# A five-part tower on eight cores: the second block's queries computed once and laid out by transfers inside SBUF

## The chip, the cores and the metric

The kernel runs on the eight cores of one Trainium2 chip. The cores share nothing while it runs: each takes 4 of the 32 batches. The metric is the device time of one execution in microseconds (us), that is, of its slowest core. The engines of a core are called as the profile calls them: PE (TensorE, the matmuls), DVE (VectorE), ACT (ScalarE), POOL (GpSimd) and SP (SyncE, which issues all transfers here).

## What is computed

Per batch a sequence of 367 rows of 128 goes through a convolution, a one-head attention, an expert layer, an eight-head attention and a routed expert layer, each added to its input. The change touches the eight-head attention, cut here to what matters (8 heads of 16 columns):

```python
qkv = x @ qkv_w.T + qkv_b                 # x: layer-normed rows
qkv = qkv.reshape(b, s, h, 3, c)          # h = 8 heads, c = 16
q, k, v = (qkv[..., 0, :], qkv[..., 1, :], qkv[..., 2, :])
scores = jnp.einsum('bshc,bthc->bhst', q, k) * factor
attn = jax.nn.softmax(scores, axis=-1)
ctx = jnp.einsum('bhst,bthc->bshc', attn, v).reshape(b, s, d)
return ctx @ out_w.T + out_b
```

## The kernel before

**Blocks and lanes.** A batch runs through three streams of steps: a (convolution, first attention, expert layer), b (eight-head attention) and c (routed experts). Steps are named like b0.qk1: stream, batch, step. Two lanes hold the buffers of a and b, so batches 0 and 1 run side by side, then 2 and 3; c0 runs beside a2 and a3, c1 beside b2 and b3, and c2 and c3 at the end. The 367 rows of a batch are held as columns, padded to 372, in 3 chunks of 124.

**Order.** For each of PE, DVE, ACT and POOL the table ORDER lists the steps of all batches in the order in which the engine goes through them (lines 90 to 209). An engine takes its list strictly in order; semaphores between the engines do the rest. SP has no list: after the loads it waits for each batch's result and stores it (lines 571 to 594).

**Precision.** Matmuls of 372 columns run in float32r, a rounded float32. Where more precision is wanted, an operand is split into a rounded high half and a low half that holds the rest, and a product is made of three matmuls (mm3, lines 705 to 709). Query and key get theirs through stacking: the 128 partitions of a tile are for one pair of heads 2 x 4 blocks of 16, and one matmul over all 128 sums high x high, low x high and high x low.

**Block b, by steps.**
- b.turn1 (PE, ACT, DVE): the normed rows are transposed; ACT makes the rounded copy XHb and a plain copy for the values (lines 1173 and 1174), DVE the rest XLb (line 1437).
- b.qk0 to b.qk3, each also with /k: for each of four pairs of heads PE makes one product for Q and one for K, 8 mm3 a batch (line 885). ACT writes the rounded part of the blocks that are to hold a low half (line 1182), DVE subtracts it and so leaves high and low halves in one tile (lines 1443 and 1450). The product's three PSUM banks are taken in turn, so the fourth product waits for DVE. In the keys' tile one block holds a one in one place.
- POOL makes two copies of each pair's keys, KZ, each with the other head's partitions set to zero (line 685).
- b.s0 to b.s11 (PE line 911, DVE line 1461): 24 matmuls give the scores with queries as rows; DVE takes each row's maximum. b.maxT: the negated maxima are transposed by PE, and DVE adds them into the block of Q that was left zero (lines 1467 and 1473, four additions b.maxT/0 to /3).
- b.st0 to b.st7 (PE line 948, ACT line 1208): 24 matmuls give the scores with keys as rows, now with the maximum subtracted through the one in the keys; ACT takes the exponentials. b.av0 and b.av1 multiply them with the values, b.ctx, b.ctxT and b.proj finish the block.

b.rstd1 (POOL line 608) is the reciprocal root of the layer norm, b.bias (line 677) adds the projection's bias, b.presets sets constants. In c, c.p and c.q are first products of an expert, c.e its second ones, which DVE adds up (line 1551).

## Time and profile before

| | |
|---|---|
| time, median of 3 runs (lowest to highest) | 338.09 us (337.65 to 339.74) |
| profiled execution: its time, and the span of its slowest core | 340.2 us, 338.4 us |
| spans of the eight cores in it | 334.2 to 338.4 us |
| granted TensorE clock, the eight cores | 0.970 to 0.985 of full speed |
| busy: PE, DVE, ACT, POOL | 306.4, 217.6, 173.4, 73.1 us |

The profile is one execution; its rows are of its slowest core, core 5. Times are counted from the start of that core's span. The span runs from the first to the last instruction; the execution's own time is 1.8 us more. Busy time is the time in which at least one instruction of the engine was under way. Matmuls are pipelined: one of 372 columns is listed with 0.33 us or more, but the next starts before it has ended.

### The profile page before, as it was taken

How to read it: one execution, taken by the hardware profiler on the slowest of the kernel's cores; microseconds unless marked ns; L12 is line 12 of the kernel's file. 1: busy time of each engine (PE TensorE's matmuls, PEld its weight loads, DVE VectorE, ACT ScalarE, POOL GpSimd, SP SyncE). 2: the span in 40 equal slices, each digit the busy share in tenths (PEclk: the TensorE clock that was granted, in tenths of full speed). 3: DMA queues.
4: the chain of work that ended last, by engine and by line, in shares of the span. 5: the costliest groups of instructions: out<-in, count | busy, mean ns of one | idle time of the engine just before them, and what ended most of it. 6: DMA issues, size and time to landing. Idle time of an engine off the chain costs nothing.

```text
span 338.4 us, 5406 instructions; the slowest of 8 cores (334.2 to 338.4 us)
## 1 busy us (share of the span) xinstructions
PE 306.4 (91%) x1978; PEld 257.7 (76%) x1978; DVE 217.6 (64%) x657; ACT 173.4 (51%) x355; POOL 73.1 (22%) x122
## 2 busy tenths in 40 slices
...
DMA packets 3618, 7.45 MB, mean 22 GB/s; under 512 B 460, under 2 KB 2568, under 8 KB 3336
## 3 DMA queue, kind: packets, MB, share of 16 engines
...
q14 instruction: 10, 0.08, 0.1%
...
## 4 chain that ended last, share of the span: by engine, by line
PE 67%; DVE 19%; ACT 8%; issue 2%; POOL 1%; DMA 1%; SPq 0%; DVEq 0%; ACTq 0%
PE PC L1052 8%; PE P L707 6%; ACT ET L1208 6%; PE P L709 6%; PE P L708 5%; DVE MX L1461 5%; PE P L930 5%; PE P L736 4%; PE P L948 3%; PE P L1052 3%; PE P L791 3%; PE P L911 3%; PE PC L707 2%; PE P L851 2%; PE P L819 2%
## 5 line engine op out<-in xcount | busy, mean ns | idle before, releaser
L1461 DVE TENSOR_REDUCE MX<-P 124x1 f32<-124x367 f32 x96 | 45.2, 530 | 5.4 <-PE P L911 5.1
L1208 ACT ACTIVATE ET<-P 124x372 f32<-124x372 f32 (+1 forms) x96 | 39.7, 496 | 5.9 <-PE P L948 4.7
L1239 ACT ACTIVATE G<-PC,C 128x372 f32<-128x372 f32 x48 | 26.7, 570 | 26.2 <-PE PC L709 25.9
L1052 PE MATMUL PC<-W,G 128*124 128x128 f32 x288 | 38.1, 275 | 0.9 <-ACT G L1239 0.4
L1052 PEld LDWEIGHTS PC<-W,G 128*124 128x124 f32 x288 | 35.7, 186 | 2.5 <-ACT G L1239 1.5
L948 PE MATMUL P<-Q,KZ 128*124 128x372 f32 (+1 forms) x96 | 32.8, 394 | 2.0 <-ACT ET L1208 0.9
L911 PE MATMUL P<-KZ,Q 128*124 128x372 f32 x96 | 28.9, 364 | 2.2 <-DVE MX L1461 0.9
L608 POOL TENSOR_TENSOR smA<-smA,EXPO 124x3 f32<-124x3 f32 (+1 forms) x12 | 12.2, 1013 | 83.0 <-DVE smA L1359 44.6
L948 PEld LDWEIGHTS P<-Q,KZ 128*124 128x124 f32 (+1 forms) x96 | 16.4, 182 | 14.9 <-ACT ET L1208 6.3
L1182 ACT ACTIVATE QKL<-P,C 128x372 fp32r<-128x372 f32 x32 | 19.7, 662 | 14.8 <-PE P L709 12.7
L1551 DVE SCALAR_TENSOR_TENSOR HC<-PC,CB,HC 124x128 f32<-124x128 f32 x72 | 20.8, 344 | 8.5 <-PE PC L1052 8.3
L608 POOL TENSOR_TENSOR smB<-smB,EXPO 124x3 f32<-124x3 f32 x8 | 6.8, 855 | 85.0 <-DVE smB L1268 85.0
L911 PEld LDWEIGHTS P<-KZ,Q 128*124 128x124 f32 x96 | 16.7, 184 | 8.6 <-DVE MX L1461 6.7
L707 PE MATMUL PC<-XHc,WH 128*128 128x372 f32 x48 | 19.4, 404 | 1.4 <-DVE HC L1551 1.2
L930 PE MATMUL P<-ET,V 124*32 124x372 f32 (+1 forms) x192 | 17.7, 494 | 2.1 <-ACT ET L1208 2.0
L1087 ACT ACTIVATE E1t<-P,C 128x372 f32<-128x372 f32 x16 | 9.0, 572 | 18.2 <-PE P L709 18.2
L685 POOL TENSOR_SCALAR KZ<-QKL,C 128x372 fp32r<-128x372 f32 x32 | 18.1, 578 | 0.0
L736 PE MATMUL P<-W,XX 128*124 128x128 f32 x120 | 17.4, 310 | 0.0
L736 PEld LDWEIGHTS P<-W,XX 128*124 128x124 f32 x120 | 16.6, 220 | 0.6 <-issue 0.6
L709 PE MATMUL PC<-XHc,WL 128*128 128x372 f32 x48 | 16.2, 338 | 0.0
L708 PE MATMUL PC<-XLc,WH 128*128 128x372 f32 x48 | 16.2, 338 | 0.0
L1239 ACT ACTIVATE G<-P,C 128x372 f32<-128x372 f32 x16 | 9.0, 570 | 14.0 <-PE P L709 14.0
...
## 6 DMA issues: line engine op xcount, KB each, us to landing
...
XX<-in_x SPq DMA_DIRECT2D x8, 95.5 KB, 6.5
...
```

What stands on the lines that cost most here:

```text
L707: pe.matmul(o, wt[0], xt[0], start=first, stop=False)
L708: pe.matmul(o, wt[0], xt[1], start=False, stop=False)
L709: return pe.matmul(o, wt[1], xt[0], start=False, stop=last)
L736: mm = pe.matmul(tm(1, l.P)[:, c, :], l.XX[:, c * TP + 2 * j:c * TP + 2 * j + TP], w("conv", j), start=(j == 0), stop=(j == NPAIR - 1))
L911: pe.matmul(l.P[0:TP, (1 + u) % 3, 0:NT], chunk(l.Q[:, h // 2, :], c), l.KZ[:, h, :], start=True, stop=True).then_inc(l.s1_mm.sem, 1)
L930: mm = pe.matmul(l.P[32 * j:32 * j + 32, 0, 0:NT], l.V[0:keys(k), k, 4 * q + j, :], l.ET[0:keys(k), (4 * q + j) % ET_HEADS, k, :], start=( ...
L948: pe.matmul(l.P[0:keys(k), st_bank(i), 0:NT], chunk(l.KZ[:, h, :], k, keys(k)), l.Q2[:, h // 2, :], start=True, stop=True).then_inc(l.st_m ...
L1052: mm = pe.matmul(tm((e + 1) % 2, k.PC)[:, c, :], chunk(k.G1[:, (2 * e + j) % 4, :], c), w("w2", 2 * e + j), start=(j == 0), stop=(j == 1))
L1208: s.activation(l.ET[0:rows, h % ET_HEADS, k, :], l.P[0:rows, st_bank(i), 0:NT], ACT.Exp, scale=FACTOR).then_inc(l.exp1.sem, 1)
L1239: s.activation(k.G1[:, t % 4, :], k.PC[:, bank, 0:NT], ACT.Gelu, bias=col("b1", t))\
L1461: v.tensor_reduce(l.MX[:, u // CH, u % CH:u % CH + 1], l.P[0:TP, (1 + u) % 3, 0:L], AX.X, ALU.max)\
L1551: last = v.scalar_tensor_tensor(out=k.HC[:, c, :], in0=tm((e + 1) % 2, k.PC)[:, c, :], scalar=k.CB[:, c, e:e + 1], in1=k.HC[:, c, :], op0= ...
```

## The change

The query product is made once per batch for all eight heads (b.q): 128 columns, ordered by place of the head in its pair, by column and by pair. ACT writes the rounded high half into QK[0], DVE the rest into QK[1] (with the whole bias). Three transfers per batch, issued by SP, bring them into Q: from 128 partitions with 372 columns each into 32 partitions with 4 x 372, so that each pair of heads has its own part; the high half goes to the first and second block of 32 partitions, the low half to the third (sp_m). The last 32 partitions hold the maxima. The four key products stay (b.k0 to b.k3), their blocks are laid out anew to fit, and the tile QK holds two query and four key parts. The first score pass (b.s) runs over the first 96 partitions only, and waits for the transfers; the addition of the maxima (b.maxT/0 to /3) becomes a copy from PSUM into the last 32 partitions. The weights to be loaded and split shrink by 3 x 128 columns. SP's steps become a list, too, with the stores between the transfers, and the four other lists are woven anew.

```diff
+MAX_AT = 96
...
-SPLIT = [("k1", 512), ("e1", 512), ("k2", 8 * D), ("qk", 8 * D), ("w1", E1 * H1)]
-
-COLS = [("bk1", 4), ("be1", 4), ("bk2", 2), ("ln_g", 1), ("ln_b", 1), ("attn_b", 1), ("qkb", 8), ("b1", 16),
-        ("qkb_low", 8), ("q_low", 1), ("k_low", 1), ("head", 2), ("vb", 1)]
+SPLIT = [("k1", 512), ("e1", 512), ("k2", 8 * D), ("qk", 5 * D), ("w1", E1 * H1)]
+
+COLS = [("bk1", 4), ("be1", 4), ("bk2", 2), ("ln_g", 1), ("ln_b", 1), ("attn_b", 1), ("qb", 1), ("b1", 16),
+        ("kb", 4), ("kb_low", 4), ("k_low", 1), ("head", 2), ("vb", 1)]
...
-        b0.turn1 a1.last b0.qk0 b0.qk0/k b0.qk1 b0.qk1/k b0.qk2 b0.qk2/k b0.qk3 b0.qk3/k b0.values b1.turn1
+        b0.turn1 a1.last b0.q b0.k0 b0.k1 b0.k2 b0.k3 b0.values b1.turn1 b0.s0 b0.s0/1 b0.s1 b0.s1/1 b1.q
...
+    "sync": """
+        m0.hi m0.lo m1.hi m1.lo o0.out m2.hi m2.lo m3.hi m3.lo o1.out o2.out o3.out
...
+            def sp_m(b):
+                l, n = ab_of(b)
+
+                def queries(block, x):
+                    sp.dma_start(l.Q[block * 2 * HD:(block + 1) * 2 * HD, :, :].bitcast(F32), l.QK[:, x, :].bitcast(F32))\
+                        .then_inc(l.q_moved.sem, 16)
+
+                yield "m.hi"
+                sp.wait_ge(l.qk_act.sem, l.qk_act.at(n, 1))
+                queries(0, 0)
+                queries(1, 0)
+
+                yield "m.lo"
+                sp.wait_ge(l.qk_dve.sem, l.qk_dve.at(n, 1))
+                queries(2, 1)
...
-            for b in range(NB):
-                store(b)
+            run_streams(ORDER["sync"], sp_m, sp_o, names="mo")
...
-                    g.wait_ge(l.kc_out.sem, l.kc_out.at(n, p + 1))
+                    yield f"b.k{p}"
+                    g.wait_ge(l.qk_dve.sem, l.qk_dve.at(n, p + 2))
                     gate(4 * b + p)
                     for i in range(2):
-                        last = g.tensor_scalar(l.KZ[:, 2 * p + i, :], l.QKL[:, (2 * p + 1) % 4, :], col("head", i), 0.0,
+                        last = g.tensor_scalar(l.KZ[:, 2 * p + i, :], l.QK[:, 2 + p, :], col("head", i), 0.0,
...
+                for i, name in enumerate(("b.q", "b.k0", "b.k1", "b.k2", "b.k3")):
+
+                    yield name
+                    if i == 0:
                         pe.wait_ge(hi_split.sem, 5)
                         pe.wait_ge(lo_split_g.sem, 5)
-                        pe.wait_ge(rest_loaded.sem, 16)
                         pe.wait_ge(l.xb_out.sem, l.xb_out.at(n, 1))
                         pe.wait_ge(l.xb_lo.sem, l.xb_lo.through(n))
-                    for i in (2 * p, 2 * p + 1):
-                        if i % 2 == 1:
-                            yield f"b.qk{p}/k"
-                        if i >= 3:
-                            taken = l.q_out if i % 2 == 1 else l.kc_out
-                            pe.wait_ge(taken.sem, taken.at(n, (i - 3) // 2 + 1))
-                        mm3(l.P[:, (1 + i) % 3, 0:NT], ws("qk", i), (l.XHb[:, :], l.XLb[:, :])).then_inc(l.qk_mm.sem, 1)
+                    if i == 2:
+                        pe.wait_ge(l.xb_out.sem, l.xb_out.at(n, 2))
+                    if i >= 3:
+                        pe.wait_ge(l.qk_dve.sem, l.qk_dve.at(n, i - 2))
+                    mm3(l.P[:, (1 + i) % 3, 0:NT], ws("qk", i), (l.XHb[:, :], l.XLb[:, :])).then_inc(l.qk_mm.sem, 1)
...
-                            pe.wait_ge(l.presets.sem, 1)
-                            pe.wait_ge(l.q_out.sem, l.q_out.through(n))
-                        if u == 1:
-                            pe.wait_ge(l.kc_out.sem, l.kc_out.through(n))
+                            pe.wait_ge(l.q_moved.sem, l.q_moved.through(n))
+                        if u < 2:
+                            pe.wait_ge(l.qk_dve.sem, l.qk_dve.at(n, u + 4))
                         if u == 2:
                             pe.wait_ge(l.xb_out.sem, l.xb_out.through(n))
                         if u >= 3:
                             pe.wait_ge(l.s1_max.sem, l.s1_max.at(n, u - 2))
                         if c == 0 and h % 2 == 0:
-                            pe.wait_ge(l.q_out.sem, l.q_out.at(n, h // 2 + 1))
                             pe.wait_ge(l.k_out.sem, l.k_out.at(n, h // 2 + 1))
-                        pe.matmul(l.P[0:TP, (1 + u) % 3, 0:NT], chunk(l.Q[:, h // 2, :], c), l.KZ[:, h, :],
+                        pe.matmul(l.P[0:TP, (1 + u) % 3, 0:NT], chunk(l.Q[0:MAX_AT, h // 2, :], c), l.KZ[0:MAX_AT, h, :],
...
-                for i in range(8):
-
-                    yield f"b.qk{i // 2}" if i % 2 == 0 else f"b.qk{i // 2}/k"
-                    if i >= 4:
-                        taken = l.q_out if i % 2 == 0 else l.k_out
-                        s.wait_ge(taken.sem, taken.at(n, i // 2 - 1))
-                    s.wait_ge(l.qk_mm.sem, l.qk_mm.at(n, i + 1))
-                    s.activation(l.QKL[:, i % 4, :], l.P[:, (1 + i) % 3, 0:NT], ACT.Identity, bias=col("qkb_low", i),
-                                 scale=col("q_low" if i % 2 == 0 else "k_low")).then_inc(l.qk_low.sem, 1)
+
+                yield "b.q"
+                s.wait_ge(l.qk_mm.sem, l.qk_mm.at(n, 1))
+                s.activation(l.QK[:, 0, :], l.P[:, 1, 0:NT], ACT.Identity, bias=col("qb")).then_inc(l.qk_act.sem, 1)
+                for p in range(4):
+
+                    yield f"b.k{p}"
+                    s.wait_ge(l.qk_mm.sem, l.qk_mm.at(n, p + 2))
+                    s.activation(l.QK[:, 2 + p, :], l.P[:, (2 + p) % 3, 0:NT], ACT.Identity, bias=col("kb_low", p),
+                                 scale=col("k_low")).then_inc(l.qk_act.sem, 1)
...
+                v.wait_ge(l.qk_act.sem, l.qk_act.at(n, 1))
+                v.scalar_tensor_tensor(out=l.QK[:, 1, :], in0=l.P[:, 1, 0:NT], scalar=col("qb"), in1=l.QK[:, 0, :],
+                                       op0=ALU.add, op1=ALU.subtract).then_inc(l.qk_dve.sem, 1)
...
-                    v.wait_ge(l.qk_low.sem, l.qk_low.at(n, 2 * p + 1))
-                    v.scalar_tensor_tensor(out=l.Q[:, p, :], in0=l.P[:, (1 + 2 * p) % 3, 0:NT], scalar=col("qkb", 2 * p),
-                                           in1=l.QKL[:, 2 * p % 4, :], op0=ALU.add,
-                                           op1=ALU.subtract).then_inc(l.q_out.sem, 1)
-
-                    yield f"b.qk{p}/k"
-                    v.wait_ge(l.qk_low.sem, l.qk_low.at(n, 2 * p + 2))
-                    at = (2 * p + 1) % 4
-                    v.scalar_tensor_tensor(out=l.QKL[:, at, :], in0=l.P[:, (2 + 2 * p) % 3, 0:NT],
-                                           scalar=col("qkb", 2 * p + 1), in1=l.QKL[:, at, :], op0=ALU.add,
-                                           op1=ALU.subtract).then_inc(l.kc_out.sem, 1)
...
+                    v.wait_ge(l.qk_act.sem, l.qk_act.at(n, p + 2))
+                    v.scalar_tensor_tensor(out=l.QK[:, 2 + p, :], in0=l.P[:, (2 + p) % 3, 0:NT], scalar=col("kb", p),
+                                           in1=l.QK[:, 2 + p, :], op0=ALU.add, op1=ALU.subtract).then_inc(l.qk_dve.sem, 1)
...
-                    v.tensor_tensor(l.Q2[:, p, :], l.P[:, 0, 0:NT], l.Q[:, p, :], ALU.add).then_inc(l.q2_out.sem, 1)
+                    v.tensor_copy(l.Q[MAX_AT:128, p, :], l.P[MAX_AT:128, 0, 0:NT]).then_inc(l.q2_out.sem, 1)
...
+    q = np.zeros((D, 2, HD, 4), f)
+    qb = np.zeros((2, HD, 4), f)
+    k = np.zeros((D, 4, 4, 2, HD), f)
+    kb = np.zeros((4, 4, 2, HD), f)
     for h in range(NH):
-        for s in range(2):
-            for blk in range(1, 4):
-                qk[:, h // 2, s, h % 2, blk] = qkv[h, s].T
-                qkb[h // 2, s, h % 2, blk] = qkv_b[h, s]
-    for p in range(4):
-        qkb[p, 1, :, 0, p] = 1.0
-    low = np.zeros((2, 2, 4, HD), f)
-    low[0, :, 3], low[1, :, 2] = 1.0, 1.0
-    split = {"k1": a["L0_attn_Wk1"].T, "e1": a["L0_attn_We1"].T, "k2": blocks(a["L0_attn_Wk2"].T), "qk": qk.reshape(D, -1),
+        q[:, h % 2, :, h // 2] = qkv[h, 0].T
+        qb[h % 2, :, h // 2] = qkv_b[h, 0]
+        for blk in range(3):
+            k[:, h // 2, blk, h % 2] = qkv[h, 1].T
+            kb[h // 2, blk, h % 2] = qkv_b[h, 1]
+        kb[h // 2, 3, h % 2, h // 2] = 1.0
```

Elsewhere the lists differ in many places; three of them follow, as the engines' instructions stand in the program (line, operation, written tile, read tiles, shape, number in a row; the number behind a tile's name is the lane).

DVE from batch 0's subtractions to its maxima. Before (three subtractions of batch 0 and batch 1's BN_STATS stand ahead of these rows):

```order
L1264 TENSOR_TENSOR smB_1<-smB_1 124x1
L1266 BN_AGGR mvB_1<-stB_1 124x2 x3
L1268 TENSOR_SCALAR smB_1<-mvB_1 124x3
L1450 SCALAR_TENSOR_TENSOR QKL_0<-P_0,C,QKL_0 128x372
L1443 SCALAR_TENSOR_TENSOR Q_0<-P_0,C,QKL_0 128x372
L1450 SCALAR_TENSOR_TENSOR QKL_0<-P_0,C,QKL_0 128x372
L1424 TENSOR_SCALAR NBt_1<-HN_1,mvB_1,smB_1 124x128 x3
L1443 SCALAR_TENSOR_TENSOR Q_0<-P_0,C,QKL_0 128x372
L1450 SCALAR_TENSOR_TENSOR QKL_0<-P_0,C,QKL_0 128x372
L1461 TENSOR_REDUCE MX_0<-P_0 124x1 x2
L1437 TENSOR_TENSOR XLb_1<-P_1,XHb_1 128x372
L1461 TENSOR_REDUCE MX_0<-P_0 124x1 x11
```

Now (from batch 0's first subtraction on):

```order
L1459 SCALAR_TENSOR_TENSOR QK_0<-P_0,C,QK_0 128x372
L1278 BN_STATS stB_1<-HN_1 124x6 x3
L1281 TENSOR_TENSOR smB_1<-smB_1 124x1
L1283 BN_AGGR mvB_1<-stB_1 124x2 x3
L1285 TENSOR_SCALAR smB_1<-mvB_1 124x3
L1465 SCALAR_TENSOR_TENSOR QK_0<-P_0,C,QK_0 128x372 x2
L1441 TENSOR_SCALAR NBt_1<-HN_1,mvB_1,smB_1 124x128 x3
L1465 SCALAR_TENSOR_TENSOR QK_0<-P_0,C,QK_0 128x372 x2
L1454 TENSOR_TENSOR XLb_1<-P_1,XHb_1 128x372
L1475 TENSOR_REDUCE MX_0<-P_0 124x1 x13
```

Five subtractions stand where eight stood, and batch 1's XLb has moved from behind the second maximum to ahead of the first.

POOL between batch 0's reciprocal root (smB_0) and its first key mask (KZ_0). Before:

```order
L608 TENSOR_TENSOR smB_0<-smB_0,EXPO 124x3
L603 TENSOR_TENSOR GATE<-GATE 128x1
L677 TENSOR_TENSOR HN_0<-HN_0,OB 124x384
L603 TENSOR_TENSOR GATE<-GATE 128x1
L685 TENSOR_SCALAR KZ_0<-QKL_0,C 128x372 x2
L608 TENSOR_TENSOR smB_1<-smB_1,EXPO 124x3
```

Now:

```order
L626 TENSOR_TENSOR smB_0<-smB_0,EXPO 124x3
L657 TENSOR_TENSOR WL<-WS,WH 128x320
L685 MEMSET V_1 124x24x15
L686 MEMSET V_1 124x24
L687 MEMSET M_1 124x384
L626 TENSOR_TENSOR smB_1<-smB_1,EXPO 124x3
L621 TENSOR_TENSOR GATE<-GATE 128x1
L696 TENSOR_TENSOR HN_0<-HN_0,OB 124x384
L621 TENSOR_TENSOR GATE<-GATE 128x1
L704 TENSOR_SCALAR KZ_0<-QK_0,C 128x372 x2
```

Half of the query and key weights' low part, lane 1's constants and batch 1's reciprocal root now stand ahead of b0.bias and the first key mask.

DVE around batch 2's maxima (MX_0; lane 0 holds batch 2, lane 1 batch 3; HC is an output of c1). Before:

```order
L1461 TENSOR_REDUCE MX_0<-P_0 124x1 x2
L1467 TENSOR_SCALAR M_0<-MX_0 124x6x4
L1551 SCALAR_TENSOR_TENSOR HC_0<-PC,CB_0,HC_0 124x128 x3
L1473 TENSOR_TENSOR Q_0<-P_0,Q_0 128x372 x3
L1461 TENSOR_REDUCE MX_1<-P_1 124x1 x4
L1473 TENSOR_TENSOR Q_0<-P_0,Q_0 128x372
L1461 TENSOR_REDUCE MX_1<-P_1 124x1 x13
```

Now:

```order
L1475 TENSOR_REDUCE MX_0<-P_0 124x1 x3
L1481 TENSOR_SCALAR M_0<-MX_0 124x3x2x4
L1475 TENSOR_REDUCE MX_1<-P_1 124x1
L1487 CAST Q_0<-P_0 32x372
L1475 TENSOR_REDUCE MX_1<-P_1 124x1 x3
L1487 CAST Q_0<-P_0 32x372 x2
L1475 TENSOR_REDUCE MX_1<-P_1 124x1
L1487 CAST Q_0<-P_0 32x372
L1475 TENSOR_REDUCE MX_1<-P_1 124x1 x8
L1565 SCALAR_TENSOR_TENSOR HC_0<-PC,CB_0,HC_0 124x128 x3
L1475 TENSOR_REDUCE MX_1<-P_1 124x1 x10
```

c1's output that stood ahead of the first update of Q (c1.e6) is now behind 13 of batch 3's maxima, and of these 22 instead of 17 come after the first update.

## Rows read from the trace of the kernel before

**Rows 1.** The page's chain that ended last: shares of the span by engine.

```profile
PE 67%; DVE 19%; ACT 8%; issue 2%; POOL 1%; DMA 1%; SPq 0%; DVEq 0%; ACTq 0%
```

**Rows 2.** Busy by stretch: length; PE, PEld, DVE, ACT, POOL (instructions); PEclk; DMA, GB/s.

```profile
60.00:83.20 23.20, 19.72 (x98) 14.81 (x99) 12.58 (x47) 12.11 (x26) 3.31 (x4) 0.93 0.00 1
83.20:106.00 22.80, 19.59 (x87) 13.60 (x87) 22.11 (x53) 11.92 (x22) 12.26 (x25) 1.00 0.01 1
219.00:257.00 38.00, 36.68 (x238) 33.09 (x237) 36.25 (x95) 21.95 (x40) 14.50 (x30) 1.00 0.00 1
257.00:274.00 17.00, 16.31 (x110) 10.13 (x108) 9.33 (x22) 12.75 (x32) 0.00 (x0) 1.00 0.00 0
274.00:290.00 16.00, 15.09 (x96) 8.61 (x96) 8.12 (x33) 11.03 (x26) 0.86 (x1) 0.89 0.05 13
308.00:333.00 25.00, 24.73 (x192) 24.07 (x190) 9.77 (x34) 10.30 (x19) 0.00 (x0) 1.00 0.01 2
```

**Rows 3.** PE's timeline, b0's products: start us, duration us, engine, line, operation.

```profile
83.80 0.33 PE L707 MATMUL P<-XHb,WH 128*128 128x372 f32 x1
83.97 0.34 PE L708 MATMUL P<-XLb,WH 128*128 128x372 f32 x1
```

**Rows 4.** DVE's timeline, batch 0 from the first subtraction to Q's update.

```profile
84.70 0.60 DVE L1443 SCALAR_TENSOR_TENSOR Q<-P,C,QKL 128x372 fp32r<-128x372 f32 x1
...
88.09 0.59 DVE L1443 SCALAR_TENSOR_TENSOR Q<-P,C,QKL 128x372 fp32r<-128x372 f32 x1
88.60 0.59 DVE L1450 SCALAR_TENSOR_TENSOR QKL<-P,C,QKL 128x372 fp32r<-128x372 f32 x1
...
91.27 1.04 DVE L1461 TENSOR_REDUCE MX<-P 124x1 f32<-124x367 f32 x2
...
92.68 4.99 DVE L1461 TENSOR_REDUCE MX<-P 124x1 f32<-124x367 f32 x11
...
107.03 1.00 DVE L1473 TENSOR_TENSOR Q<-P,Q 128x372 fp32r<-128x372 f32 x2 [0.25 <-PE P L917]
```

**Rows 5.** DVE's groups: shapes, count, busy us, mean ns, idle before.

```profile
L1473 DVE TENSOR_TENSOR Q<-P,Q 128x372 fp32r<-128x372 f32 x16 | 7.8, 536 | 1.6 <-PE P L917 1.6
...
L1339 DVE COPY E1t<-P 124x372 f32<-124x372 f32 x4 | 2.2, 544 | 4.6 <-PE P L809 4.6
```

**Rows 6.** POOL's timeline, batches 0 and 1: reciprocal root, gate, masks, bias.

```profile
87.75 0.86 POOL L608 TENSOR_TENSOR smB<-smB,EXPO 124x3 f32<-124x3 f32 x1 [0.52 <-DVE smB L1268]
88.58 0.19 POOL L603 TENSOR_TENSOR GATE<-GATE 128x1 f32<-128x1 f32 x1
88.75 1.14 POOL L685 TENSOR_SCALAR KZ<-QKL,C 128x372 fp32r<-128x372 f32 x2
...
91.33 1.00 POOL L677 TENSOR_TENSOR HN<-HN,OB 124x384 f32<-124x384 f32 x1
```

**Rows 7.** PE's timeline, batch 2's first product and first transposed score.

```profile
223.82 0.41 PE L707 MATMUL P<-XHb,WH 128*128 128x372 f32 x1
...
254.85 0.58 PE L948 MATMUL P<-Q,KZ 128*124 128x372 f32 x2
```

**Rows 8.** DVE's timeline, batch 2: c1.e6 and the first updates of Q.

```profile
253.47 0.86 DVE L1551 SCALAR_TENSOR_TENSOR HC<-PC,CB,HC 124x128 f32<-124x128 f32 x3
254.24 1.44 DVE L1473 TENSOR_TENSOR Q<-P,Q 128x372 fp32r<-128x372 f32 x3
```

**Rows 9.** Loads of x by halves (lines 567, 568): landing; SP's issue of one.

```profile
DMA to landing us min/median/max: 2.4/5.9/10.8
DMA to landing us min/median/max: 3.5/7.1/12.2
1.31 0.57 SPq L568 DMA_DIRECT2D XX<-in_x  x1
```

**Rows 10.** ACT's timeline, batch 0's first copies and batch 1's last one in b1.turn1.

```profile
84.00 1.76 ACT L1182 ACTIVATE QKL<-P,C 128x372 fp32r<-128x372 f32 x3
...
91.22 0.48 ACT L1174 ACTIVATE CT<-P 128x372 f32<-128x372 f32 x1
```

**Rows 11.** PE's timeline, a0.turn2 with the wait ahead of it.

```profile
60.34 0.54 PE L827 MATMUL P<-W,NA 124*128 124x124 f32 x3 [1.60 <-DVE NA L1365]
```

More of the change, by code:

```diff
@@ new lines @@
+        c0.p2 c0.e2 c0.e2/1 c0.e2/2 c0.q2 a3.attend c0.p3 c0.e3 c0.e3/1 c0.e3/2 c0.q3 a2.turn2 c0.p4 c0.e4
+        c0.e4/1 c0.e4/2 a2.attn c0.q4 a3.attend/1 a3.attend/2 c0.p5 c0.e5 c0.e5/1 c0.e5/2 c0.q5 a2.fc1_0
+        a2.fc1_1 a2.fc1_2 c0.p6 c0.e6 c0.e6/1 c0.e6/2 c0.q6 a2.fc1_3 a3.turn2 c0.e7 c0.e7/1 c0.e7/2 a2.fc2
+        a3.attn c1.turn2 a2.fc2/1 c1.router a2.fc2/2 a2.fc2/3 a3.fc1_0 a3.fc1_1 a3.fc1_2 c1.first a3.fc1_3
+        a2.last a3.fc2 c1.combT a3.fc2/1 a3.fc2/2 c1.bias a3.fc2/3 c1.p0 c1.e0 c1.e0/1 c1.e0/2 b2.turn1
@@ L174 @@
[L174 to L177 removed]
+        a0.tanh s0.k1 s0.e1 a0.turn1 a0.hid0/e s0.k2 s0.fc1 a1.tanh a0.hid1/e a0.hid2/e a0.hid3/e s0.qk
@@ new lines @@
+        a0.queries a0.keys a0.emb a1.turn1 a0.exp s0.w1/0 a1.hid0/e a0.probsT a0.probsT/2 a1.hid1/e
+        a1.hid2/e a1.hid3/e a1.queries a1.keys a1.emb a0.turn2 a0.turn2/1 a1.exp a1.probsT a1.probsT/2
+        a0.fc1_0 a0.fc1_1 a0.fc1_2 a0.fc1_3 a0.fc2 a1.turn2 a1.turn2/1 a0.gelu a1.fc1_0 a1.fc1_1 a1.fc1_2
+        a1.fc1_3 a1.fc2 b0.turn1 a1.gelu b0.q b0.k0 b0.k1 s0.w1/1 b0.k2 b0.k3 b0.values b1.turn1 b1.q b1.k0
+        b1.k1 b1.k2 b1.k3 b1.values b0.st0 b0.st0/1 b0.st0/2 b0.st1 b0.st1/1 b0.st1/2 b0.st2 b0.st2/1
```

255 lines of the change are left out of this document (123 added, 132 removed).

## Prediction, before the changed kernel had run

> **What bounds the kernel now.** I read the page's chain first, then the spans of the eight cores, the busy time by stretch, and last the timelines of the two attention stretches. The chain of work that ended last lies on PE for 67% and on DVE for 19% [rows 1], so a saving counts where one of the two sets the pace, and I go stretch by stretch. In 308 to 333 us PE is busy for 24.73 of 25 us and DVE for 9.77: there only PE work counts, and the change takes none from it. In 83.2 to 106 us, batch 0's queries, keys and first score pass, DVE is busy for 22.11 of 22.8 us and PE for 19.59. In 219 to 257 us, the same for batches 2 and 3 with c1 woven in, DVE has 36.25 and PE 36.68 of 38 us: both are full. In 257 to 274 us, where the exponentials run, DVE has only 9.33 of 17 us [rows 2]. So the 36 PE, 12 ACT and 12 DVE instructions that the change removes, all of them from query making, leave just the two stretches where DVE, or both engines, are full.
>
> All times below are of the profiled execution: span 338.4 us, 340.2 us in all. The median of the three timed runs is 338.09 us, 2.1 us under it; I carry the saving over unscaled.
>
> **The change part by part.**
>
> *Query products.* Of 24 products of 128x372 per batch 9 go. Back to back they start 0.17 us apart (83.80, 83.97) [rows 3], so a batch loses 1.53 us of PE and a pair of batches 3.06 us.
>
> *Splits.* Three ACT copies and three DVE subtractions per batch go. DVE's start 0.51 us apart (88.09, 88.60) [rows 4]: 1.53 us a batch. ACT is full in neither stretch [rows 2], so I count its share as nothing.
>
> *Batch 0's first score.* Between DVE's first subtraction (84.70) and its first maximum (91.27) lie 6.57 us [rows 4] without a gap; three subtractions less give 89.74. In the new order batch 1's turned input (XLb, 0.45 us) stands ahead of that maximum. It needs ACT's two copies, which before end with the one at 91.22 [rows 10]; they hang on the last products and subtractions of batch 0, so I estimate their end at 90.2. So DVE waits half a microsecond, and the first maximum starts at 90.65, 0.6 us earlier than now.
>
> *Up to batch 0's Q.* From the first maximum to the first update of Q (107.03) lie 15.76 us [rows 4]. Three subtractions and the XLb now done ahead go: 1.98 us. First maximum and this give 0.6 + 2.0 = **2.6 us**. The order after it is the same in kind: four maxima stand between Q's first and last update, before and after, so the exponentials start as much earlier.
>
> *Update of Q.* The addition over 128 partitions becomes a copy of 32. The addition takes 536 ns; a copy of as many columns from PSUM, on 124 partitions, 544 ns [rows 5]. Fewer partitions are not fewer columns: I take no change. The lower bound would be the whole addition gone, 16 x 0.46 = 7.4 us of DVE, which no row suggests.
>
> Between two DVE instructions that follow at once there is an overlap: 11 maxima of 0.53 us take 4.99 us [rows 4], so they start 0.446 us apart, 0.084 us before the one ahead has ended. The new copies start at partition 96, everything else in this stretch at 0. If two instructions that start at different partitions cannot overlap, each run of copies loses the overlap twice, where it begins and where it ends. In the new order the copies stand in 3, 1, 3 and 2 runs for the four batches: 18 seams of 0.084 us, 1.5 us, of which the 12 of batches 0 and 2 lie in full stretches, **1.0 us**. No row shows such a seam; the sum leaves it out, and it is a rival below. The Trainium skill (VectorE: DVE Perf Modes, "Two Vector instructions with no wait between them") has that rule: an instruction that starts in another group of 32 partitions than the last read or write of the same memory waits until every earlier one has finished. By it the sum would be 5.8 us instead of 6.8; no run here shows it yet.
>
> *The transfers.* Per batch SP issues three of 190.5 KB. No row shows a transfer from SBUF to SBUF. The nearest are the loads of 95.5 KB in the same short rows: 2.4 us from issue to landing for the fastest, 3.5 us for the first of the second half, up to 12.2 us behind megabytes of weights; an issue holds SP for 0.57 us [rows 9]. I take 3.5 us for the last of three, bounds 2.4 and 12.2. In batch 0 ACT's query copy is the first of the three that start at 84.00 [rows 10], so the high half is there at 84.66; SP issues at 84.7, 85.3 and 85.9 and all has landed at 89.4. The first score must start at 90.2 to serve the maximum at 90.65: 4.3 us from the last issue, 0.8 us to spare. In batch 2 the high half is there about 1.5 us after PE starts the product (0.5 us of product, ACT's copy, their hand-overs), the last issue 1.2 us later; between the query's product (0.5 us) and the first score PE has four key products, two products and two experts' outputs of c1, values and a turn, by my estimate 6.9 us. That leaves some 4.7 us from the last issue. Batches 1 and 3 have over 10 us. Cost: nothing, under that cover; a landing later than 4.3 us would add to the end one for one, in batch 0 and in batch 2. Behind the new waits on SP stand the output stores; o0 stands ahead of batch 2's transfers, and every list ends c0 before it begins b2's query, so neither is late.
>
> *POOL in batch 0.* The key masks now stand behind batch 1's reciprocal root and b0's bias: 0.86, 0.19 and 1.00, then 0.19 and 1.14 us for the first masks [rows 6]. With b1's statistics done at 86.5 (84.70, one subtraction, some 1.3 us of small instructions) and the hand-overs that makes 90.0, also just ahead of 90.2. Nothing, with 0.2 us to spare.
>
> *Batches 2 and 3.* PE goes from the first query product at 223.82 to the first transposed score at 254.85 [rows 7], 31.0 us. Out of that go 18 matmuls (3.06), four score matmuls of b3 that the new order puts later (0.68) and a third of c1.e7 (0.45): 4.2 us. DVE loses more in the same span: six subtractions (3.1), c1.e6 (0.77 us, now ahead of Q's update at 254.24 [rows 8], then under the exponentials) and six of b3's maxima (2.7). What moves finds 7.7 us of idle DVE in 257 to 274 [rows 2]. PE sets the gain: at most 4.2 us; at least 2.9, if the 1.3 us that PE idles there now (38 less 36.68 [rows 2]) are paid again. I take **3.5 us**.
>
> *Phase a and setup.* The new order puts a1's queries, keys and embedding, some 6 us of PE, between a0.attend and a0.turn2, where PE now waits 1.60 us [rows 11]; it opens a wait of about 1.4 us ahead of a1.hid0, which needs DVE after a0's three maxima, and one like it ahead of a0.fc1_0. At the start kb no longer stands ahead of a0.hid0, which brings some back. Adding up the steps by their durations now, I estimate b0 ready **0.7 us** earlier; bounds 1.4 later and 3 earlier.
>
> *Sum.* 0.7 + 2.6 + 3.5 = 6.8 us: 340.2 becomes 333.4, and 338.1 becomes **331.3 us**. Phases c0/a2/a3 and c2/c3 stay.
>
> **Rivals.**
> 1. *Seams on DVE*, as above: 1.0 us back, **332.3 us**. For it: the overlap is there to be lost; against: nothing on this chip here starts at another partition.
> 2. *The clock.* With fewer matmuls between the waits PE's granted clock could fall more often. In 274 to 290 us, with PE waiting for exponentials, it is 0.89 [rows 2], so a mixture of its two levels, 1.2 and 2.4 GHz; 0.11 x 16 = 1.8 us of work at most. Two more such stretches on the slowest core: 3.6 us, **334.9 us**. Against it: in 83 to 106 and 219 to 257 us the clock stays at 1.00.
> 3. *Waits at the new seams.* The engines take their lists in order. If the steps that I found just in time (POOL's masks, XLb, c1's outputs in b2) each come a microsecond late, half of the gain goes: **335 us**.
> 4. *A larger gain.* PE idles 3.5 us in 60 to 83.2 us (23.2 less 19.72 [rows 2]); if the new order closes all of that, **327.8 us**. Against: I found new waits where old ones went.
> 5. *Slower: the transfers land late.* Place: PE's first score of batches 0 and 2, with all of DVE's maxima behind it. With landing time L the price is 2 x (L - 4.3) us; at L = 7.7 us the gain is eaten, at the 12.2 us of [rows 9] it is 15.8 us: **347 us**. For it: three transfers of 571 KB in all at once, in rows of 1.5 KB; against: those long landings lay behind megabytes of weights, and here the queue is empty.
>
> **How the numbers follow.** Forecast 0.40, seams 0.14, clock 0.14, waits 0.14, larger gain 0.10, late transfers 0.08. A measurement of this kernel tells about 1% from no change, so faster means under 334.7 us: forecast, seams, larger gain and half of the clock's, 0.71. Waits and the rest of the clock's are the same, 0.21; slower 0.08. The predicted time is the forecast's, 331.3 us; its own range is 329.5 to 333. The range of 327 to 336 us leaves out the late transfers, and thin ends of the larger gain and of waits, some 0.18.
>
> **What would show it.** The products of query and keys: 5 groups of three per batch, still 0.17 us apart. First maximum of batch 0 some 0.6 us earlier against b0.turn1, first update of Q 2.6 us. PE's first score of batches 0 and 2 must not be released by a transfer; if it is, landing over 4.3 us shows why. Copies of 32 partitions of about 0.54 us; the starts after them 0.45 or 0.53 us later tell whether the seams cost. From b2's query to its first transposed score some 27.5 us instead of 31. Wrong it would be if the exponentials start that much earlier but the end does not, or if phase a ends later than now.

## The result, and the profile after

The median of eight runs went from 338.07 to 336.31 us (335.39 to 336.53), 1.8 us. Over all runs the ratio is 0.9924 with an interval of 0.9896 to 0.9952, a gain of 0.8% or 2.6 us (the means are 338.79 and 336.22). 6.8 us and 331.3 us were forecast, and the measured time lies just above the end of the range, 336. The profiled execution took 336.5 us; its slowest core, core 1, spans 334.7 us, the other seven 328.8 to 333.4. So its fastest core was 5.4 us faster than the fastest before (334.2), the slowest only 3.7 us (338.4): part of what the change saves, the clock of TensorE takes back, on some cores more than on others.

The best single view is PE's timeline cut where a stage begins, the same on all cores. Each figure is the time from one start on PE to the next, in us; the last row goes to the end of the span:

| stretch of PE | before, 8 cores | after, mean of 8 | after, core 4 | after, core 1 | my sum |
|---|---|---|---|---|---|
| start to b0's first product | 79.5 to 83.2, mean 80.9 | 79.5 | 78.0 | 82.5 | -0.7 |
| to b0's first transposed score | 24.4 | 24.3 | 23.8 | 25.0 | -2.6 |
| to b1's last transposed score | 32.7 | 33.2 | 32.6 | 33.6 | 0 |
| to b2's first product | 83.5 | 82.5 | 82.5 | 82.5 | 0 |
| to b2's first transposed score | 31.0 | 26.8 | 26.8 | 26.9 | -3.5 |
| to b3's last transposed score | 29.0 | 30.6 | 30.6 | 30.6 | 0 |
| to the end | 53.0 to 55.7, mean 53.8 | 54.2 | 55.0 | 53.6 | 0 |

In the mean of the cores the span is 4.1 us shorter, instead of 6.8. The 1.4 us of the first row are no more than executions of one order differ by (e5_old_a below), and the execution that was profiled before lies 2.1 us above its median; so the runs gained less than these two profiles differ by.

The chain of core 1, the page's part 4, answers to [rows 1]:

```profile
PE 72%; DVE 10%; ACT 9%; DMA 4%; issue 3%; POOL 1%; SPq 1%; DVEq 0%; ACTq 0%
```

DVE's share has halved, PE's grew, and transfers (DMA) went from 1% to 4%. The granted clock in 40 slices of some 8.4 us, from the pages of three cores (before, core 4; after, core 4; after, core 1):

```profile
PEclk9998999899999999999999999999999999999998
```

```profile
PEclk9999999999789999999999999999999997999997
PEclk9969999998965799999999999999999999999999
```

Before, none of the eight cores lost any clock between 67 and 140 us; after, all eight did, between 85 and 116 us. The granted clock has only two values in these traces, full (2.4 GHz) and half (1.2 GHz); the first half-clock stretch begins 8.4 to 9.1 us behind b0's first product on every core. Counted as time at full clock, three cores lost 3.4 us there, the others 6.8 to 8.5. Busy time of core 1 from b0's first product to its first score, and on to its first transposed score (columns as in [rows 2]):

```profile
82.50:90.30 7.80, 4.61 (x25) 3.47 (x25) 6.65 (x19) 5.67 (x10) 4.49 (x9) 1.00 0.49 74
90.30:107.50 17.20, 15.84 (x50) 12.24 (x51) 14.83 (x33) 3.59 (x6) 9.48 (x20) 0.64 0.15 35
```

The same two stretches before, on core 4:

```profile
80.50:88.20 7.70, 6.17 (x34) 4.93 (x34) 7.03 (x21) 5.64 (x10) 4.42 (x10) 1.00 0.00 1
88.20:105.00 16.80, 14.48 (x60) 9.40 (x60) 16.52 (x37) 7.60 (x13) 8.68 (x19) 1.00 0.01 1
```

In the first stretch PE is now busy for 59% instead of 80%; in the second its clock is 0.64, and it is "busy" for longer with ten matmuls fewer. PE's own timeline of core 1 shows the waits that came in, and then the products at half clock:

```profile
82.52 0.41 PE L726 MATMUL P<-XHb,WH 128*128 128x372 f32 x1 [0.49 <-DVE XLb L1454]
...
84.58 0.44 PE L726 MATMUL P<-XHb,WH 128*128 128x372 f32 x1 [0.27 <-DVE QK L1459]
...
86.29 0.44 PE L726 MATMUL P<-XHb,WH 128*128 128x372 f32 x1 [0.93 <-DVE QK L1465]
...
88.69 0.54 PE L886 MATMUL P<-W,NBt 124*128 124x124 f32 x3 [0.91 <-DVE NBt L1441]
...
90.29 0.77 PE L927 MATMUL P<-KZ,Q 96*124 96x372 f32 x3 [1.06 <-DMA Q<-QK]
...
95.55 0.51 PE L726 MATMUL P<-XHb,WH 128*128 128x372 f32 x1
95.86 0.51 PE L727 MATMUL P<-XLb,WH 128*128 128x372 f32 x1
```

Five waits add up to 3.66 us in 8.3. Products then start 0.31 us apart, not 0.17: 1.2 GHz, not 2.4. DVE, which set the pace here, now waits for PE (core 1, answers to [rows 4]):

```profile
83.92 0.60 DVE L1459 SCALAR_TENSOR_TENSOR QK<-P,C,QK 128x372 fp32r<-128x372 f32 x1
...
90.15 0.55 DVE L1454 TENSOR_TENSOR XLb<-P,XHb 128x372 fp32r<-128x372 f32 x1 [0.49 <-ACT CT L1190]
90.76 1.88 DVE L1475 TENSOR_REDUCE MX<-P 124x1 f32<-124x367 f32 x4
93.14 3.22 DVE L1475 TENSOR_REDUCE MX<-P 124x1 f32<-124x367 f32 x7 [0.50 <-PE P L927]
97.03 0.99 DVE L1475 TENSOR_REDUCE MX<-P 124x1 f32<-124x367 f32 x2 [0.67 <-PE P L927]
...
103.66 0.99 DVE L1475 TENSOR_REDUCE MX<-P 124x1 f32<-124x367 f32 x2 [0.61 <-PE P L927]
...
106.43 0.55 DVE L1487 CAST Q<-P 32x372 fp32r<-32x372 f32 x1
```

From the first subtraction to the first maximum it takes 6.84 us, 0.27 more than before; from there to the first update of Q 15.67 instead of 15.76.

### The profile page after: what moved, and what is told of

Same layout as the page of the kernel before. It is cut to its first block, busy times and chain, and to the rows that moved or that the text cites. A ratio compares the mean times of both kernels' runs of the same rounds, so it can differ in the third digit from the quotient of the medians.

```text
span 334.7 us, 5303 instructions; the slowest of 8 cores (328.8 to 334.7 us)
## 1 busy us (share of the span) xinstructions
PE 298.7 (89%) x1942; PEld 254.8 (76%) x1942; DVE 215.5 (64%) x645; ACT 168.1 (50%) x343; POOL 72.0 (21%) x122
## 4 chain that ended last, share of the span: by engine, by line
PE 72%; DVE 10%; ACT 9%; DMA 4%; issue 3%; POOL 1%; SPq 1%; DVEq 0%; ACTq 0%
PE PC L1068 8%; PE P L726 6%; PE P L964 6%; PE P L927 6%; PE P L728 6%; PE P L727 6%; PE P L946 4%; PE P L755 4%; ACT ET L1225 3%; PE P L1068 3%; PE P L810 3%; DMA Q<-QK 3%; PE P L870 2%; PE PC L726 2%; PE PC L728 2%
## 5 line engine op out<-in xcount | busy, mean ns | idle before, releaser
L1475 DVE TENSOR_REDUCE MX<-P 124x1 f32<-124x367 f32 x96 | 46.1, 533 | 6.9 <-PE P L927 6.1
L1225 ACT ACTIVATE ET<-P 124x372 f32<-124x372 f32 (+1 forms) x96 | 41.1, 489 | 5.8 <-PE P L964 3.9
L1256 ACT ACTIVATE G<-PC,C 128x372 f32<-128x372 f32 x48 | 26.9, 571 | 27.7 <-PE PC L728 27.4
L964 PE MATMUL P<-Q,KZ 128*124 128x372 f32 (+1 forms) x96 | 35.3, 409 | 2.5 <-ACT ET L1225 1.1
L927 PE MATMUL P<-KZ,Q 96*124 96x372 f32 x96 | 33.0, 404 | 1.8 <-DMA Q<-QK 1.1
L964 PEld LDWEIGHTS P<-Q,KZ 128*124 128x124 f32 (+1 forms) x96 | 17.8, 195 | 16.6 <-ACT ET L1225 9.6
L927 PEld LDWEIGHTS P<-KZ,Q 96*124 96x124 f32 x96 | 19.9, 215 | 7.4 <-DVE MX L1475 4.7
L755 PE MATMUL P<-W,XX 128*124 128x128 f32 x120 | 18.2, 315 | 0.0
L704 POOL TENSOR_SCALAR KZ<-QK,C 128x372 fp32r<-128x372 f32 x32 | 18.2, 579 | 0.0
L755 PEld LDWEIGHTS P<-W,XX 128*124 128x124 f32 x120 | 17.4, 226 | 0.0
L1565 DVE SCALAR_TENSOR_TENSOR HC<-P,CB,HC 124x128 f32<-124x128 f32 x24 | 6.9, 345 | 15.3 <-PE P L1068 15.3
```

The source lines that it names most:

```text
L755: mm = pe.matmul(tm(1, l.P)[:, c, :], l.XX[:, c * TP + 2 * j:c * TP + 2 * j + TP], w("conv", j), start=(j == 0), stop=(j == NPAIR - 1))
L927: pe.matmul(l.P[0:TP, (1 + u) % 3, 0:NT], chunk(l.Q[0:MAX_AT, h // 2, :], c), l.KZ[0:MAX_AT, h, :], start=True, stop=True).then_inc(l.s1_m ...
L964: pe.matmul(l.P[0:keys(k), st_bank(i), 0:NT], chunk(l.KZ[:, h, :], k, keys(k)), l.Q[:, h // 2, :], start=True, stop=True).then_inc(l.st_mm ...
L1225: s.activation(l.ET[0:rows, h % ET_HEADS, k, :], l.P[0:rows, st_bank(i), 0:NT], ACT.Exp, scale=FACTOR).then_inc(l.exp1.sem, 1)
L1256: s.activation(k.G1[:, t % 4, :], k.PC[:, bank, 0:NT], ACT.Gelu, bias=col("b1", t))\
L1475: v.tensor_reduce(l.MX[:, u // CH, u % CH:u % CH + 1], l.P[0:TP, (1 + u) % 3, 0:L], AX.X, ALU.max)\
```

## The experiments

Theory: the products that the change removes kept PE at work in batch 0; without them PE waits, its clock falls, and the scores run at half clock. Rivals: the late transfers are the price; their traffic lowers the clock; seams on DVE. An unread matmul is one of 128x372 into a PSUM bank that nobody reads then; where its bank or operands could be in use, a wait stands ahead of it. The diffs are cut to the lines that matter, and some lines are shortened. Each ratio is to the kernel before, measured beside the run.

**The kernel before, with less work on PE (e4_before_less).** The cleanest test: no transfer, the old order.

```diff
-mm3(l.P[:, (1 + i) % 3, 0:NT], ws("qk", i), (l.XHb[:, :], l.XLb[:, :]))
+if n == 0 and i % 2 == 0: pe.matmul(l.P[:, (1 + i) % 3, 0:NT], ws("qk", i)[0], l.XHb[:, :], start=True, stop=True)
+else: mm3(...)
```

> The kernel before, with nothing changed but that the queries of batches 0 and 1 are made of one matmul each instead of three (the low parts are left out): 16 matmuls of 0.17 us less on PE, no transfers, the old order. Theory (clock): PE now waits for DVE in the stretch of 83 to 91 us where it worked, and then its clock falls to half for some 7 us in most cores, as in the changed kernel, where before it stayed at 1.00; less work, but 338 to 341 us. Rival B (the transfers' traffic lowers the clock) and the plain view that DVE sets the pace there: the clock stays at 1.00, 337 to 338.1 us.

Ratio 1.0028 (1.0002 to 1.0054): less work and no gain, rather a loss. All eight cores run at half clock within 81 to 106 us, and the way from b0's first product to its first transposed score grew from 24.4 to between 25.3 and 26.7 us. The same two stretches on its core 1:

```profile
80.40:88.80 8.40, 6.89 (x26) 5.53 (x26) 7.46 (x21) 5.64 (x10) 5.17 (x12) 0.66 0.00 1
88.80:106.50 17.70, 15.32 (x53) 9.64 (x51) 16.11 (x36) 8.08 (x13) 7.82 (x17) 0.87 0.01 1
```

With no transfer under way the clock falls all the same. It falls even sooner, 2.3 to 5.4 us behind b0's first product, when only some of the 16 removed matmuls lie behind PE. The rival of the transfers' traffic is not needed.

**Work for PE in the waits (e1_fill).**

```diff
+def fill(count, tile):
+    for _ in range(count):
+        pe.matmul(PC[:, 0, 0:NT], ws("qk", 0)[0], tile, start=True, stop=True)
```

> The changed kernel with 16 matmuls of 128x372 more on PE, whose products nobody reads, in the places where PE waits in batch 0: 2 ahead of b.q, 1 and 4 ahead of the third and fourth key product, 4 ahead of batch 1's turn, 5 ahead of the first score. Theory (clock): after the waits of 82.5 to 90.3 us PE's granted clock falls to half for 7 to 8 us; with PE at work in the waits the half-clock stretch is gone, the way from the first product of batch 0 to its first transposed score shrinks from 23.8 to 25.0 us (by core) to about 22, and the median goes from 336.3 to about 333.5 us. Rival A (the transfers' landing is the price): they still land 7.7 us after the first product, no change, 336.3 us. Rival B (the transfers' traffic lowers the clock): the half-clock stretch stays, 336.3 us or more.

The half clock that began some 9 us behind b0's first product is gone on seven cores, though the transfers run as before, and there the way to the first transposed score takes 22.5 to 23.0 us instead of 23.8 to 25.0. But a stretch came at 97 to 114 us instead, and on seven cores one at 275 to 283, which only three cores of the changed kernel had. Core 5, 8.3 us a slice:

```profile
PEclk9968999998998799999999999999999997999998
```

The mechanism was right; the time did not come back: the ratio is 0.9911 (0.9876 to 0.9946), not to be told from the changed kernel's 0.9924, where 333.5 us were expected.

**The transfers earlier (e2_early).**

```diff
-sp.wait_ge(l.qk_act.sem, l.qk_act.at(n, 1))        # and the wait for DVE's low half
+sp.wait_ge(l.xb_out.sem, l.xb_out.at(n, 1))        # XHb is moved in place of QK
```

> The changed kernel, but the three transfers carry the normed rows XHb instead of the query parts (the queries are left out of the scores), so they are issued about 2.5 to 3.5 us earlier; number, size and queue are unchanged. Theory (clock): PE's wait of 1.06 us for the transfers in batch 0 goes, but DVE's XLb ended at 90.70 us, where the first score ended too (90.73), so the first maximum starts at most 0.1 us earlier; the half-clock stretches stay; median 335.8 to 336.5 us. Rival A (the landing is the price, and moves everything behind it): 1 us less in batch 0 and some in batch 2, 334.5 to 335.3 us.

Ratio 0.9925 (0.9900 to 0.9951), as the changed kernel. Batch 0's first score comes 6.7 us after the first product, not 7.7; the first transposed score is hardly earlier (23.5 to 24.8 us against 23.8 to 25.0). On core 2 the first maximum comes 6.69 us after the first subtraction, 0.15 sooner: XLb, behind batch 1's turn, is just as late as the transfers were. In batch 2 the way to the first score shrank from 7.6 or 7.7 to 7.3 us. So the late landing costs some 0.15 and 0.3 us, and it is not where most of the gain went.

**Seams (e3_cast128).**

```diff
-v.tensor_copy(l.Q[MAX_AT:128, p, :], l.P[MAX_AT:128, 0, 0:NT])
+v.tensor_copy(l.Q[:, p, :], l.P[:, 0, 0:NT])
```

> The changed kernel with the copies of the maxima over all 128 partitions from partition 0 on, instead of 32 partitions from 96 on; the columns are the same (the queries in Q are overwritten, so the second score pass works with the maxima alone). Theory (seams): the maximum behind a copy and the copy behind a maximum start about 0.45 us after the instruction ahead, not 0.57 us as now; 18 seams of some 0.1 us, of which about half lie where DVE is full: 335 to 336 us. Rival (the start partition doesn't matter): 0.57 us stays, 336.3 us.

DVE around batch 0's copies, first the changed kernel (core 1), then this one (core 2):

```profile
108.95 0.55 DVE L1487 CAST Q<-P 32x372 fp32r<-32x372 f32 x1
109.53 0.54 DVE L1475 TENSOR_REDUCE MX<-P 124x1 f32<-124x367 f32 x1
110.10 1.02 DVE L1487 CAST Q<-P 32x372 fp32r<-32x372 f32 x2
```

```profile
104.56 0.53 DVE L1487 CAST Q<-P 128x372 fp32r<-128x372 f32 x1
105.02 0.53 DVE L1475 TENSOR_REDUCE MX<-P 124x1 f32<-124x367 f32 x1
105.46 0.98 DVE L1487 CAST Q<-P 128x372 fp32r<-128x372 f32 x2
```

Where the start partition changes, the next instruction starts 0.57 to 0.58 us later; where it doesn't, 0.44 to 0.46. That the copies are of 32 partitions is not the reason: the second of the changed kernel's two copies in a row starts 0.47 us behind the first (1.02 less 0.55). A seam costs 0.12 us. The stretch from b0's first to b1's last transposed score takes 32.1 to 32.2 us, against 32.6 on the three cores of the changed kernel that keep their clock there; the one of b2 and b3 takes 0.15 us less. The ratio, 0.9910 (0.9870 to 0.9950), is too wide to show it. Seams are real and worth some 0.5 us.

**The old order of phase a (e5_old_a).** The four lists up to batch 0's turn as before (tensor shown).

```diff
-a0.window a0.conv a0.conv/1 a0.conv/2 a1.window a1.conv a1.conv/1 a0.turn1 a1.conv/2 a0.hid0 ...
+PA, the part of the old list ahead of b0.turn1
```

> The changed kernel with the four lists up to batch 0's turn put back to the order of the kernel before (setup and phase a; POOL's up to b0.rstd1). My sum gave the new order of phase a 0.7 us. Theory: the first product of batch 0 comes 0.7 to 1.5 us later than in the changed kernel on cores with the same clock history ahead of it, everything behind it takes as long; median 336.5 to 338. Rival (the order of phase a is worth nothing, and the difference lies in the clock of the start alone): 336.3 us.

Ratio 0.9912 (0.9885 to 0.9939), b0's first product at 78.6 to 81.7 us, in the mean of the cores 79.8; the changed kernel has 79.5, the one before 80.9. So the new order is 0.3 us earlier than the old one here, and executions of one order differ by more: e2_early and e3_cast128, with the changed kernel's lists up to there, have 80.5 and 80.4 in the mean, e4_before_less, with the lists of before, 79.6. What moves it most is the half clock between 16 and 78 us, which takes from 0 to 6.8 us by core and execution. No gain of the new order shows.

**More work for PE in batch 0 (e6_fill_b), then in three more places (e7_fill_all).**

```diff
+if u >= 3 and b == 0: fill(1, l.XHb[:, :])           # e6: after each score; 5 ahead of b0.maxT
+if b == 0: fill(16, WH[:, 0:NT])                     # e7: ahead of a0's first turn
+if j == 0 and n == 0: fill(8, WH[:, 0:NT])           # e7: ahead of a0.fc1_0 and a1.fc1_0
+if b == 3 and h >= 5: fill(1, WH[:, 0:NT], ab_lanes[0].P[:, 0, 0:NT])   # e7
```

> e1_fill (16 unread matmuls in batch 0's waits) and on top one unread matmul of 128x372 after each of batch 0's scores from the fourth on (21) and 5 ahead of its maxT. Theory (idle PE makes the clock fall some microseconds later): the half-clock stretch that e1_fill moved from 87 to 97 us to 103 to 114 us goes or moves on, batch 0's and 1's stretch from the first product to the last transposed score of batch 0 takes 54 to 55 us where e1_fill had 55.7 to 57, and the median is 333 to 335 us. Rival (a half-clock stretch comes anyway, only its place changes, because PE does more): it reappears later, among the transposed scores of batches 0 and 1 or in c0, and the median stays at 335.5 to 336.5 us.

> e6_fill_b with unread matmuls in three more places where PE waits and the clock falls behind it: 16 ahead of a0's first turn (17 to 20.5 us), 8 each ahead of the first matmul of the expert layer of a0 and a1 (59 and 73 us), one ahead of each of the last 9 transposed scores of batch 3 (into lane 0's bank, 272 to 279 us). Theory: the half-clock stretches at 18 to 27, 57 to 62 or 73 to 78, and 275 to 283 us go too; 331 to 333 us. Rival (they come anyway, elsewhere): 335 to 337 us, with as much clock lost in all as in the changed kernel.

e6 gave 0.9941 (0.9915 to 0.9967): its rival held, the half clock only moved, on seven cores to 103 to 115 us and on all to 273 to 283. e7 gave 0.9792 (0.9744 to 0.9840), 331.97 us, with all cores between 328.7 and 330.1. The clock of core 0:

```profile
PEclk9999999999999899999999999999999999999998
```

**What each place is worth (e10_less_b0, e11_before_fill).** e7 without batch 0's unread matmuls, and the kernel before with those of a0, a1 and b3 alone.

```diff
-fill(...) in pe_b, batches 0 and 1       # e10, from e7
+fill(...) in a0, a1, b3                  # e11, into the kernel before
```

> e7_fill_all without all unread matmuls in batch 0's and 1's stretch; those of a0, a1 and b3 stay. What e7_fill_all lost then stands alone: Theory (PE's waits in batch 0 lower the clock): half-clock stretches of 3.4 us of lost work or more come back at 87 to 110 us on every core; the first to the last transposed score and the way to it take 1 to 2.5 us longer; ratio to before 0.982 to 0.988, 333 to 334.5 us. Rival (the gain of e7_fill_all was that of a0, a1 and b3 alone): 0.979, 332 us.

> The kernel before with the unread matmuls of a0, a1 and b3 (41, as in e10_less_b0), nothing else. It tells how much of e7_fill_all's gain lies in what the kernel before loses too. Theory: its clock stays full in batch 0 by itself and the half-clock stretches at 21 to 31, 57 to 66 and 279 to 287 us go, so its slowest core comes near its best one now, 334.2 us of span, about 335.5 us, ratio 0.990 to 0.994; e7_fill_all beats it by 3 to 4 us, which is what the change is worth with the clock kept. Rival (before loses nothing to the clock that counts): 338 us.

e10 gave 0.9868 (0.9833 to 0.9904), 334.17 us, with half clock again on every core, from 84.7 to 87.5 us on; core 0:

```profile
PEclk9999999999767899999999999999999999999998
```

So, with the other three places filled, batch 0's waits cost 0.76%, 2.2 to 2.6 us; the two intervals overlap a little, but e9 and e12 below repeat e7's ratio. With those places not filled, the unread matmuls of batch 0 showed no gain (e1, e6): it takes both. e11 gave 0.9988 (0.9960 to 1.0016): against my expectation the kernel before gains nothing, since on four cores a half clock comes at 104 to 114 us instead, and b3's unread matmuls make the stretch of b2's and b3's transposed scores 0.8 us longer on every core (as in e7). With the same unread matmuls of a0, a1 and b3, the change with those of batch 0 is 2.0% faster than the kernel before (0.9792 to 0.9988), 6.6 us. That this is near the forecast's 6.8 us is partly luck: its terms are off stage by stage, e11 still loses clock on four cores, and in the mean of the profiled cores the two differ by 5.2 us.

**Versions that beat both.** e8_add and e9_best bring back the addition over 128 partitions, which has no seams, with zeros for the last 32 partitions from ACT (e8, without unread matmuls) or by two more transfers (e9, on e7); e12_group is e7 with the four copies in a row.

```diff
-v.tensor_copy(l.Q[MAX_AT:128, p, :], l.P[MAX_AT:128, 0, 0:NT])
+v.tensor_tensor(l.Q[:, p, :], l.P[:, 0, 0:NT], l.Q[:, p, :], ALU.add)                  # e8, e9
+s.activation(l.Q[MAX_AT:128, ...], W[MAX_AT:128, 0:4 * NT], ACT.Copy, scale=0.0)       # e8
+sp.dma_start(l.Q[MAX_AT:128, j:j + 2, :].bitcast(F32), CBs[1] ...)                     # e9, j = 0, 2
-b0.maxT/0 b1.s0 b1.s0/1 b1.s1 b0.maxT/1 b1.s1/1 b0.maxT/2 b0.maxT/3                    # e12, and b2, b3
+b0.maxT/0 b0.maxT/1 b0.maxT/2 b0.maxT/3 b1.s0 b1.s0/1 b1.s1 b1.s1/1
```

> The changed kernel with the update of Q as in the kernel before, an addition over 128 partitions from partition 0, for which ACT writes zeros into the last 32 partitions of Q in a wait ahead of it (one instruction of 1488 columns per batch). Theory (seams): as e3_cast128, the stretch from batch 0's first to its last transposed score shrinks by some 0.5 us, the one of batch 2 by 0.1, and the median is 335.3 to 335.9 us. Rival (ACT's zeros cost as much as the seams, or the copies are shorter than the additions): 336.3 us.

> e7_fill_all with the update of Q as an addition over 128 partitions again, for which two more transfers per batch, behind the low half's, write zeros into the last 32 partitions of Q (no engine is taken for it). Theory (seams): the stretch from batch 0's first to its last transposed score shrinks by 0.5 us and batch 2's by 0.1 us, as in e3_cast128; nothing comes back in batch 2 as in e8_add, since ACT has no zeros to write; ratio to before 0.977 to 0.978, 331.0 to 331.6 us. Rival (two more transfers disturb, or the seams are worth nothing once the clock is full): 331.9 us or more.

> e7_fill_all with the four copies of each batch's maxima one behind the other in DVE's list, where they stood between the other batch's maxima (batches 0, 2 and 3; batch 1's stood together already): 18 changes of the start partition become 8, and the copies that PE's next transposed scores wait for come up to 1.5 us earlier. Theory (seams, and PE's wait of 1.01 us for the second update of Q): the stretch from batch 0's first to its last transposed score takes 32.0 to 32.6 us instead of 33.1 to 34.6, without the two transfers that cost e9_best 0.3 to 0.7 us ahead of the first score of batches 0 and 2; ratio 0.975 to 0.978, 331.0 to 331.6 us. Rival (batch 1's maxima, put off by the copies, are missed as much): 0.979 or more, 332 us.

e8: 0.9949 (0.9917 to 0.9981). The first pair's transposed scores take 32.1 to 32.3 us, as hoped; but ACT's zeros stand 1.44 us ahead of c1's work in batch 2, where PE now waits, and the way from b2's first score to its first transposed one grew from 19.2 to between 21.4 and 23.1 us (23.1 on two cores whose clock fell there, too). e9: 0.9796 (0.9765 to 0.9826), 331.97 us again: 32.1 us on seven cores instead of e7's 33.5 to 34.6, but with two more transfers in the queue the first scores of b0 and b2 come 0.4 and 0.7 us later in the mean of the cores. e12: 0.9793 (0.9767 to 0.9820): 33.2 to 33.3 us there, and 1.0 us more between b2's first and b3's last transposed score. All three of e7, e9 and e12 beat the kernel before by the same 2% and the changed one by 1.3%.

## Why the prediction was wrong, step by step

- **Products and splits** hold: products 0.17 us apart (82.78, 82.94 on core 1), two subtractions in 1.11 us, five of each per batch.
- **Batch 0, 2.6 us: the step that failed.** It counted PE's removed products as nothing more than removed, in a stretch that DVE sets, and had no term for the clock. The runs show that they kept PE's clock. The way from b0's first product to its first transposed score became 0.1 us shorter in the mean of the cores, so 2.5 of the 2.7 us by which that mean stays behind the sum (4.1 for 6.8) are missing here; with the clock full (e1_fill, seven cores) it is 1.4 to 2.0 us shorter. DVE's own sum was right: on those seven cores it takes 13.60 us from the first maximum to the first copy, on e7's core 0, with unread matmuls between the scores, 14.04 (87.41 to 101.45), forecast 13.78; in the changed kernel it takes 15.00 us on core 4 and 15.67 on core 1, where three waits for PE of 0.50, 0.67 and 0.61 us stand.
- **The first score, 0.6 us within that step,** failed too: the first maximum comes 6.84 us behind the first subtraction, forecast 5.95. I had ACT's two copies end 5.5 us behind it; they end at 90.12, 6.2 behind. That is about what is still missing with the clock full. Batch 1's way from DVE over PE and ACT back to DVE has only two subtractions of DVE beside it.
- **The transfers** were mis-sized: 3.5 us forecast, room 4.3. Core 1's twelve:

```profile
DMA to landing us min/median/max: 3.4/4.3/5.1
```

  PE waits 1.06 us for them in batch 0, which the forecast excluded; e2_early prices it at 0.4 us in all. The last of batch 0's three lands 5.0 us behind its issue, and 6.3 us behind the first issue (83.92 to 90.25). The Trainium skill (SBUF — State Buffer, "Door 1: The DMA port swizzle" and "The DMA setup-cost knee") has 189 GB/s as measured for 1 MiB into the first 32 partitions, and some 2 us for each transfer that don't depend on its size. By these figures a batch's 571 KB would be there 3.0 + 2 = 5.0 us behind the first issue, an estimate; the trace's 6.3 us are more, and 1.3 of them lie between the first and the third issue.
- **The update of Q** holds: the copies take 547 ns in the mean, the additions 536 [rows 5]. The seam is 0.12 us, not 0.084, and costs some 0.5 us: rival 1's mechanism holds, its 1.0 us was too much. The Trainium skill (VectorE: DVE Perf Modes, "Two Vector instructions with no wait between them") has an instruction that starts in another group of 32 partitions wait until the earlier ones have finished; the rows of e3_cast128 above agree.
- **POOL's key masks** hold: the first pair is done at 89.12, ahead of the first score at 90.29.
- **Batches 2 and 3, 3.5 us,** was mis-sized: it came to 2.6. From b2's first product to its first transposed score PE needs 26.9 us, 4.2 less in the mean of the cores, the upper bound (core 1):

```profile
223.61 0.41 PE L726 MATMUL P<-XHb,WH 128*128 128x372 f32 x1 [0.15 <-DVE XLb L1454]
...
250.51 0.33 PE L964 MATMUL P<-Q,KZ 128*124 128x372 f32 x1
```

  But the next stretch grew by 1.6 us. I had found room for the moved work of DVE there, 7.7 us; the moved work of PE, four scores and a third of c1.e7, met a PE that was busy for 16.31 of 17 us [rows 2]. By the prediction's own figures that work is some 1.1 of the 1.6 us; no run isolates it. What moves from one full stretch to the next is no saving.
- **Phase a and c0**: phase a's 0.7 us don't show. The 1.4 us by which the first product comes earlier in the two profiles are luck, as the scatter shows: over four runs with the new lists up to there (the changed kernel, e2, e3, e8) the mean of the cores lies between 79.5 and 80.5 us, over three with the old ones (before, e4, e5) between 79.6 and 80.9. The stretch of c0, a2 and a3, whose lists are woven anew too and which I held for unchanged, is 1.0 us shorter in every run with them; no run took that apart.
- **The rivals.** The clock, rival 2, decided: with fewer matmuls between the waits it did fall more often. Its price was 3.6 us; e10 against e7 shows 2.2 to 2.6. The place was wrong: I sized it by a stretch where PE waits for exponentials, and took the 1.00 of 83 to 106 us as evidence that this one was safe. It was 1.00 because of the work that the change took out.
